# Local-attention layers of a four-layer model: weighted values moved behind the scores, the MLP's half unit widened to all rows, the rotation cut into queries and keys

## The chip, the cores and the metric

The kernel runs on one core of a Trainium2 chip, in one launch. The metric is the device time of that launch in microseconds (us).

## The reference, cut to what matters

Eight blocks update x of 16 sequences x 128 rows x 256 numbers, all float32: cross attention and a feed-forward block, four times. The change lies in the feed-forward block of the second layer. That is a small transformer of its own: two layers of windowed attention with an MLP, which run over each of the 16 sequences.

```
def _layer(x, wqkv, qs, ksc, wo, lg, lb, w1, b1, w2, b2):
    h = shift_token(x)
    q, k, v = split(h @ wqkv)              # 8 heads of 64
    q = l2norm(q) * qs; k = l2norm(k) * ksc
    q, k = rotary_xpos(q, k)
    o = local_attention(q, k, v)
    x = x + o @ wo
    h = layernorm(shift_token(x)) * lg + lb
    a, g = split(h @ w1 + b1)              # 682 each: five units of 128 and one of 42
    x = x + (a * gelu(g)) @ w2 + b2
```

A sequence is as long as the window, 128 rows, so it attends within itself, under a causal mask.

## The kernel before, in words

The function `local_layers` does both layers as one pipeline of 32 steps (16 sequences times 2 layers, N = 32). Each engine runs a list of pieces written by hand (the helper `rounds`): in round t every piece runs once, in the order of the list, on step t plus the offset that stands beside the piece. Offset 0 makes queries and keys of a step, -1 its scores, -2 its weighted values and output projection, -3 its MLP, -4 its result. Rounds 0 to 31 hold a rotation, rounds 3 to 34 an MLP. Each engine works through its own list strictly in order, and waits on semaphores inside the pieces.

TensorE's round before the change (L1760 to L1762 is the list): transposed weights (`turn_weights`, L1651), scores (L1635 adds the mask, L1640 multiplies), queries and keys (`product`, L1656, into psQ), values in (L1656, into psA), weighted values (`values`, L1679), the transpositions of the normed hidden rows and of the next step's rows (L1701, L1712, both into psA), the output projection (L1693, into the right half of psB), the MLP's first two pairs of hidden units (`hidden` 0 and 1, L1732, into psQ), the first pair of down products (`down` 0, L1744, into the left half of psB), unit 4 (`hidden` 2), the transposition of rotated queries and keys (`turn`, L1758), unit 5 (`hidden` 3), and the other two pairs of down products. Every float32 matmul shows as two instructions in the trace, a transposition as one.

Weighted values: each head is a matmul of 64 columns of the array, two heads side by side. Heads 0 to 3 go to psS, which the scores used, heads 4 to 7 to psB; ScalarE copies the two pieces to oT (L1793), 256 columns each. The last unit of the MLP has 42 hidden numbers, kept in the upper 64 partitions, so its down product runs on 64 rows of the array.

Norm and rotation: ScalarE squares psQ (L1787), VectorE sums each head (L1897) and clamps the sum (L1899), GpSimd raises it to -1/2 (L1596, once for queries and once for keys), VectorE multiplies psQ by it into qn (`norms`, L1915, again twice). Then VectorE multiplies qn by cosines (`cosines`, L1930) and GpSimd by sines with the halves of each head exchanged (`rotate`, L1611: two instructions, one for each half of the heads, each over queries and keys together). VectorE adds the two into qr (`rotated`, L1937). GpSimd then scales the weights of the step before (`scaled`, L1601, twice). VectorE's list around this point was: norms of the keys, cosines, output, products 0, rotated, products 1, shifted, products 2, normed. `output` (L1921) adds the output projection to Y and takes statistics (L1924); it releases a DMA on SP's queue (L1568) that shifts Y by one row; `shifted` (L1950) waits for that DMA. `products` j (L1945) multiplies a pair of hidden units by their gates (ScalarE, L1825) into hid; `down` waits for it pair by pair.

Of the kernel before, what the change touches and what calls it, by code (L numbers as in the profile page):

```python
# [21 lines left out]
P = 128  # L22
NB, S, D = 16, 128, 256
# [1467 lines left out]
def local_layers(nc, c, gate, loads):  # L1491
# [28 lines left out]
    with Phase(nc, "L1f") as ph:  # L1520
# [36 lines left out]
        @block.sync  # L1557
        def _(sp):
            def weights_in(s):
                if s.n < NB:  # L1560
                    c.load_in_rounds(sp, loads, s.n)

            def shift(s):
                if s.n == 0:
                    sp.wait_ge(s_one, 4)
                sp.wait_ge(s_x, s.n + 1)
                after(sp, s_ln, 2 * s.n - 2)
                sp.dma_start(ysh[1:P, s.p], Y[0:P - 1, own(s), P:D]).then_inc(s_sh[s.p], 16)  # L1568
            rounds([(weights_in, 0)])
            rounds([(shift, -2)])  # L1570

        @block.gpsimd
        def _(pool):
            nc.gpsimd.memset(hT[:, :, 1, 0:1], 0.0).then_inc(s_one, 1)
            nc.gpsimd.memset(root_c[:, :], -0.5).then_inc(s_one, 1)
            nc.gpsimd.memset(spark[:, :], 0.0).then_inc(s_one, 1)
            nc.gpsimd.memset(ysh[:, :, :], 0.0).then_inc(s_one, 1)
            pool.wait_ge(s_one, 4)
# [24 lines left out]

            def rotate(s):
                pool.wait_ge(s_qn, 2 * s.n + 2)
                pool.wait_ge(s_tab, TABLE_STEPS * (layer(s) + 1))
                after(pool, s_qr, s.n)
                to, of = (t[:, :].rearrange("p w h (i d) -> p w i h d", i=2) for t in (rot, qn))
                for i, o in ((0, 1), (1, 0)):
                    sin = sinT[:, layer(s), :, i * HALF:(i + 1) * HALF].unsqueeze(2).broadcast_to([P, 2, LH, HALF])  # L1610
                    nc.gpsimd.tensor_tensor(to[:, :, i], of[:, :, o], sin, ALU.mult).then_inc(s_rot, 1)  # L1611

            def hidden_root(s):
                one = slice(s.p, s.p + 1)
                pool.wait_ge(s_mvf, s.n + 1)
                after(pool, s_ln, 2 * s.n - 2)
                nc.gpsimd.tensor_scalar(vf[:, one], mvf[:, s.p, 1:2], 1e-5, None, ALU.add).then_inc(s_rf, 1)
                pool.wait_ge(s_rf, 2 * s.n + 1)
                nc.gpsimd.tensor_tensor(rf[:, one], vf[:, one], c.half[:, :], ALU.pow).then_inc(s_rf, 1)
            rounds([(row_roots, 4), (output_bias, -3), (at(roots, 0), 0), (at(roots, 1), 0), (rotate, 0), (at(scaled, 0), -1), (at(scaled, 1), -1),  # L1620
                    (hidden_root, -2)])

        @block.tensor
        def _(pe):
            spin(nc, c, psP[:, 0], 12)
            c.wait(pe, "L1f0")
            pe.wait_ge(s_one, 3)

            def scores(s):
                pe.wait_ge(s_qT, s.n + 1)  # L1630
                pe.wait_ge(s_kT, s.n + 1)
                after(pe, s_oT, 2 * s.n - 2)
# [36 lines left out]
            def values(s):  # L1669
                pe.wait_ge(s_exp, min(2 * s.n + 3, 2 * N))  # L1670
                pe.wait_ge(s_vx, s.n + 1)
                after(pe, s_done, s.n - 1)
                for k in range(4):
                    to = psS[:, 0] if k < 2 else psB[:, :]
                    for r in range(2):
                        if k == 0:
                            pe.wait_ge(s_pT1 if r else s_pT0, s.n + 1)
                        h = 2 * k + r
                        mm = nc.tensor.matmul(to[64 * r:64 * r + 64, (k % 2) * P:(k % 2 + 1) * P], v[:, s.n % 3, h * LD:(h + 1) * LD],  # L1679
                                              pT[:, r, k * P:(k + 1) * P], start=True, stop=True, skip_group_check=True)  # L1680
                    if k % 2:
                        mm.then_inc(s_pv, 1)

            def values_in(s):
                after(pe, s_ln, 2 * (s.n - 2))
                product(psA[:, :], s, 2, s_v)

            def output(s):
                pe.wait_ge(s_oT, 2 * s.n + 2)
# [7 lines left out]
            def turn_hidden(s):  # L1697
                pe.wait_ge(s_ln, 2 * s.n + 2)
                pe.wait_ge(s_vx, min(s.n + 4, N))
                for k in range(KC):  # L1700
                    mm = nc.tensor.transpose(psA[:, k * P:(k + 1) * P], hn[:, k * P:(k + 1) * P], c.ident)  # L1701
                mm.then_inc(s_TF, 1)

            def turn_in(s):
# [4 lines left out]
                after(pe, s_vx, s.n)  # L1709
                after(pe, s_ln, 2 * (s.n - 3))  # L1710
                for k in range(KC):
                    mm = nc.tensor.transpose(psA[:, D + k * P:D + (k + 1) * P], Y[:, own(s), k * P:(k + 1) * P], c.ident)  # L1712
# [23 lines left out]
            def down(s, j):  # L1736
# [3 lines left out]
                for i in range(2):  # L1740
                    u = 2 * j + i
                    pe.wait_ge(s_act, U * s.n + u + 1)
                    of = UPPER if u == U - 1 else slice(0, P)
                    mm = nc.tensor.matmul(psB[:, 0:D], hid[of, u], part(s, UNITS_AT + u * UNIT_GLU + 2 * D, D)[of],  # L1744
# [15 lines left out]
            rounds([(turn_weights, -2), (scores, -1), (queries_keys, 0), (values_in, 0), (values, -2), (turn_hidden, -3),  # L1760
# [5 lines left out]
        def _(act):  # L1766
            c.wait(act, "L1f0")
            act.wait_ge(s_one, 3)
# [64 lines left out]
            rounds([(turned_weights, -2), (at(exps, 0), -1), (at(squares, 0), 0), (at(exps, 1), -1), (at(squares, 1), 0), (values_in, 0), (outputs, -2), (affine, -3),  # L1833
# [3 lines left out]
        def _(dve):  # L1837
# [95 lines left out]
            def rotated(s):
                dve.wait_ge(s_rot, 2 * s.n + 2)
                dve.wait_ge(s_cos, s.n + 1)
                after(dve, s_qkT, 2 * s.n)
                nc.vector.tensor_tensor(qr[:, :], cosd[:, :], rot[:, :], ALU.add).then_inc(s_qr, 1)  # L1937
# [688 lines left out]
```

## Time and profile before

| | us |
|---|---|
| median of 3 runs | 1733.2 (1731.09 to 1735.5) |
| profiled execution, its own time | 1732.85 |
| span of the profiled execution | 1731.0 |
| mean granted TensorE clock | 0.991 of full speed |
| TensorE busy | 1650.6 (95%), its weight loads 1290.1 (75%) |
| VectorE busy | 1159.0 (67%) |
| ScalarE busy | 979.4 (57%) |
| GpSimd busy | 957.2 (55%) |

The local layers begin at 468 us of the span and end at about 1140. Busy time of TensorE is modelled from the start of each matmul and overlaps the next one, so idle moments shorter than about 0.3 us do not show as idle; they show in the distance between the starts of two groups.

### The profile page before, as it was taken

The numbers are of one execution on the slowest core, as the hardware profiler recorded it, in microseconds if no ns is written. First come the engines' busy times: TensorE is split into PE (matmuls) and PEld (weight loads), VectorE is DVE, ScalarE is ACT, GpSimd is POOL, SyncE is SP. The second block draws the span as 40 slices with busy tenths as digits, with TensorE's granted clock in tenths as the row PEclk, the third lists the DMA queues.
The fourth block names the chain that finished last, engine by engine and source line by source line (L and its number), as shares of the span: only waits on it lengthen the run. The fifth ranks groups of instructions, "written<-read, shape, count | busy, mean of one in ns | idle before, by whom it ended". The sixth has DMA issues, their size and how long they took to land. (4 is left out here: it accounts for less than half of the span.)

```text
span 1731.0 us, 38609 instructions
## 1 busy us (share of the span) xinstructions
PE 1650.6 (95%) x12068; PEld 1290.1 (75%) x12068; DVE 1159.0 (67%) x3398; ACT 979.4 (57%) x2745; POOL 957.2 (55%) x1182
## 2 busy tenths in 40 slices
PE   7999799989889999999999999989998999999998
PEld 4777488858647777777777777768886888977886
DVE  4787776637556666766667676547887476647875
ACT  4677445547435666656666656537773144437775
POOL 2356676558456555665555565323677244457762
PEclk9999899999999999999999999999998999999999
DMA  4333286565210000000000000012343455542200
GB/s 156 99 99 121 77 258 205 165 219 186 76 48 5 4 4 4 5 5 4 4 4 4 5 6 4 5 45 87 121 169 140 121 139 152 150 142 76 75 26 26
DMA packets 79670, 140.29 MB, mean 81 GB/s; under 512 B 11728, under 2 KB 61104, under 8 KB 77296
## 3 DMA queue, kind: packets, MB, share of 16 engines
q1 hardware_dynamic: 65744, 98.22, 18.7%
q0 software_dynamic: 13728, 39.60, 6.2%
q8 instruction: 103, 1.69, 0.4%
q14 instruction: 95, 0.78, 0.2%
HBM read 84.88 MB, written 50.82 MB: 78 GB/s over the span
## 5 line engine op out<-in xcount | busy, mean ns | idle before, releaser
L1596 POOL TENSOR_TENSOR L1f_rn<-L1f_ss,L1f_root_c 128x8 f32<-128x8 f32 x64 | 105.4, 1647 | 184.4 <-DVE L1f_ss L1899 181.9
L1732 PE MATMUL L1f_psQ<-L1f_xT,arena 128*128 128x128 f32 x1408 | 172.4, 275 | 0.9 <-ACT L1f_xT L1807 0.9
L1732 PEld LDWEIGHTS L1f_psQ<-L1f_xT,arena 128*128 128x128 f32 x1408 | 169.5, 192 | 4.4 <-ACT L1f_xT L1807 1.1
L1825 ACT ACTIVATE L1f_sg<-L1f_psQ,vec1f 128x128 f32<-128x128 f32 x192 | 63.4, 364 | 136.9 <-PE L1f_psQ L1732 136.8
L2130 POOL DMA_INDIRECT outs_L2f<-L2f_tiles_ys,L2f_tiles_spot x79 | 76.8, 972 | 106.1 <-DVE L2f_tiles_spot L2414 89.8
L1611 POOL TENSOR_TENSOR L1f_rot<-L1f_qn,L1f_sinT 128x512 f32<-128x512 f32 x64 | 113.3, 1789 | 28.9 <-DVE L1f_qn L1915 28.9
L1945 DVE SCALAR_TENSOR_TENSOR L1f_hid<-L1f_psQ,vec1f,L1f_sg 128x128 f32<-128x128 f32 x192 | 61.2, 346 | 90.3 <-ACT L1f_sg L1825 89.8
L1656 PE MATMUL L1f_psQ<-arena,L1f_hT 128*128 128x512 f32 x256 | 118.4, 605 | 0.6 <-ACT L1f_hT L1814 0.6
L1744 PE MATMUL L1f_psB<-arena,L1f_hid 128*128 128x256 f32 (+1 forms) x384 | 99.7, 388 | 0.0
L2130 POOL DMA_INDIRECT outs_L0f<-L0f_tiles_ys,L0f_tiles_spot x79 | 76.1, 964 | 41.7 <-ACT L0f_tiles_ys L2289 33.3
L1601 POOL TENSOR_TENSOR L1f_pr<-L1f_pr,L1f_rs 128x512 f32<-128x512 f32 x64 | 95.6, 1511 | 6.2 <-DVE L1f_rs L1909 6.2
L901 ACT ACTIVATE L3x_pr<-L3x_psS,L3x_nmx 128x128 f32<-128x128 f32 x256 | 74.4, 404 | 27.3 <-DVE L3x_nmx L1056 27.3
L1775 ACT ACTIVATE L1f_pr<-L1f_psS,L1f_mx 128x128 f32<-128x128 f32 x256 | 72.9, 372 | 29.4 <-DVE L1f_mx L1872 29.4
L350 POOL TENSOR_SCALAR var<-mv 128x1 f32<-128x1 f32 x80 | 18.6, 232 | 122.2 <-DVE mv L343 114.1
L2200 PE MATMUL L2f_tiles_psH<-L2f_tiles_xT,L2f_tiles_ws 128*128 128x128 f32 x632 | 83.9, 276 | 1.0 <-DVE L2f_tiles_xT L2390 0.6
L2205 PE MATMUL L0f_tiles_psH<-arena,L0f_tiles_xT 128*128 x316 | 82.9, 385 | 1.2 <-issue 0.8
L1656 PEld LDWEIGHTS L1f_psQ<-arena,L1f_hT 128*128 128x128 f32 x256 | 46.0, 189 | 50.5 <-issue 45.9
L901 ACT ACTIVATE L0x_pr<-L0x_psS,L0x_nmx 128x128 f32<-128x128 f32 x256 | 74.5, 407 | 15.1 <-DVE L0x_nmx L1056 14.9
L2227 PE MATMUL L2f_tiles_psY<-arena,L2f_tiles_aT 128*128 x316 | 81.1, 380 | 0.0
L901 ACT ACTIVATE L2x_pr<-L2x_psS,L2x_nmx 128x128 f32<-128x128 f32 x256 | 74.4, 404 | 8.7 <-DVE L2x_nmx L1056 8.5
L1897 DVE TENSOR_REDUCE L1f_ss<-L1f_sq 128x8 f32<-128x512 f32 x64 | 43.9, 686 | 52.7 <-ACT L1f_sq L1787 52.7
L2200 PEld LDWEIGHTS L2f_tiles_psH<-L2f_tiles_xT,L2f_tiles_ws 128*128 128x128 f32 x632 | 76.9, 192 | 2.2 <-issue 1.2
(533 smaller groups left out, 4651.7 us busy)
## 6 DMA issues: line engine op xcount, KB each, us to landing
L0f_tiles_xs<-rows_L0f SPq DMA_DIRECT2D x79, 144.0 KB
L2f_tiles_xs<-rows_L2f SPq DMA_DIRECT2D x79, 144.0 KB, 2.4
arena<-in_w_L2f SPq DMA_DIRECT2D x8, 1120.0 KB, 5.8
arena<-in_w_L1f SPq DMA_DIRECT2D x8, 1088.0 KB, 7.3
L1x_got<-outs_L0f SPq DMA_DIRECT2D x16, 512.0 KB, 3.7
L3x_got<-outs_L2f SPq DMA_DIRECT2D x16, 512.0 KB, 3.4
arena<-in_w_L0f SPq DMA_DIRECT2D x8, 768.0 KB, 4.7
rows_L0f<-zero SPq DMA_DIRECT2D x31, 144.0 KB
```

Of the source, the lines that this page charges most:

```text
L901: ins = nc.scalar.activation(pr[:, s.p, g, j * P:(j + 1) * P], psS[:, g, j * P:(j + 1) * P], ACT.Exp, bias=nmx[:, s.p, 4 * g + j:4 * g + j ...
L1596: nc.gpsimd.tensor_tensor(rn[:, s.p, h], ss[:, s.p, h], root_c[:, 0:LH], ALU.pow).then_inc(s_rn, 1)
L1601: nc.gpsimd.tensor_tensor(a, a, rs[:, s.p, 4 * r:4 * r + 4].unsqueeze(2).broadcast_to([P, 4, P]), ALU.mult).then_inc(s_scaled, 1)
L1611: nc.gpsimd.tensor_tensor(to[:, :, i], of[:, :, o], sin, ALU.mult).then_inc(s_rot, 1)
L1656: mm = nc.tensor.matmul(out, hT[:, s.p, k], part(s, k * 3 * INNER + j * INNER, INNER), start=(k == 0), stop=(k == KC - 1))
L1732: mm = nc.tensor.matmul(out, w, xT[:, k], start=(k == 0), stop=(k == KC - 1), skip_group_check=True)
L1744: mm = nc.tensor.matmul(psB[:, 0:D], hid[of, u], part(s, UNITS_AT + u * UNIT_GLU + 2 * D, D)[of], start=(u == 0), stop=(u == U - 1), skip_ ...
L1775: ins = nc.scalar.activation(pr[:, s.p, r, k * P:(k + 1) * P], psS[:, r, k * P:(k + 1) * P], ACT.Exp, bias=mx[:, s.p, h:h + 1])
L2130: nc.gpsimd.indirect_dma_start(r.outs, bass.IndirectOffsetOnAxis(spot[:, t % YR:t % YR + 1], 0), ys[:, t % YR], None).then_inc(r.s_out[t % ...
L2200: mm = nc.tensor.matmul(psH[:, t % 2, m * P:(m + 1) * P], ws[:, t % 2, k * W + m * P:k * W + (m + 1) * P], xT[:, t % 2, k * P:(k + 1) * P] ...
L2205: mm = nc.tensor.matmul(psH[:, t % 2, 0:W], xT[:, t % 2, k * P:(k + 1) * P], c.arena[:, bass.ds(cols[t] + (first + k * W), W)], start=(k = ...
L2227: mm = nc.tensor.matmul(psY[:, t % 2, 0:D], aT[:, t % 2, i * P:(i + 1) * P], c.arena[:, bass.ds(cols[t] + (first + 2 * W + i * D), D)], st ...
```

## The change

TensorE's `values` runs right behind `scores` and writes all eight heads to one bank, psP[:, 0], which the transposed weights have left by then. ScalarE copies it to oT in one instruction of 512 columns, placed between the two halves of the exponentials and ahead of the squares. The two transpositions into psA move to psP[:, 1]. The last unit's down product uses all 128 rows: its lower 64 rows of hid are set to zero once, and the matching rows of the weights are zeros already. Rotation, cosines and the sum are cut into a queries part (w = 0) and a keys part (w = 1), and VectorE's list is rearranged: cosines 0, rotated 0, cosines 1, output, rotated 1, and only then products 0. VectorE's copy of transposed weights moves to the front of its list. The diff, cut to its core (waits that only follow the new counts are left out):

```
@@ gpsimd
+            nc.gpsimd.memset(hid[LOWER, U - 1], 0.0).then_inc(s_one, 1)
...
-            def rotate(s):
-                pool.wait_ge(s_qn, 2 * s.n + 2)
+            def rotate(s, w):
+                pool.wait_ge(s_qn, 2 * s.n + w + 1)
...
                 for i, o in ((0, 1), (1, 0)):
-                    sin = sinT[:, layer(s), :, i * HALF:(i + 1) * HALF].unsqueeze(2).broadcast_to([P, 2, LH, HALF])
-                    nc.gpsimd.tensor_tensor(to[:, :, i], of[:, :, o], sin, ALU.mult).then_inc(s_rot, 1)
+                    sin = sinT[:, layer(s), w, i * HALF:(i + 1) * HALF].unsqueeze(1).broadcast_to([P, LH, HALF])
+                    nc.gpsimd.tensor_tensor(to[:, w, i], of[:, w, o], sin, ALU.mult).then_inc(s_rot, 1)
...
-            rounds([..., (at(roots, 1), 0), (rotate, 0), (at(scaled, 0), -1), (at(scaled, 1), -1),
+            rounds([..., (at(roots, 1), 0), (at(rotate, 0), 0), (at(rotate, 1), 0), (at(scaled, 0), -1), (at(scaled, 1), -1),
@@ tensor
             def values(s):
-                pe.wait_ge(s_exp, min(2 * s.n + 3, 2 * N))
                 pe.wait_ge(s_vx, s.n + 1)
-                after(pe, s_done, s.n - 1)
                 for k in range(4):
-                    to = psS[:, 0] if k < 2 else psB[:, :]
...
-                        mm = nc.tensor.matmul(to[64 * r:64 * r + 64, (k % 2) * P:(k % 2 + 1) * P], v[:, s.n % 3, h * LD:(h + 1) * LD],
+                        mm = nc.tensor.matmul(psP[64 * r:64 * r + 64, 0, k * P:(k + 1) * P], v[:, s.n % 3, h * LD:(h + 1) * LD],
                                               pT[:, r, k * P:(k + 1) * P], start=True, stop=True, skip_group_check=True)
-                    if k % 2:
-                        mm.then_inc(s_pv, 1)
+                mm.then_inc(s_pv, 1)
...
             def down(s, j):
...
-                    of = UPPER if u == U - 1 else slice(0, P)
-                    mm = nc.tensor.matmul(psB[:, 0:D], hid[of, u], part(s, UNITS_AT + u * UNIT_GLU + 2 * D, D)[of],
+                    mm = nc.tensor.matmul(psB[:, 0:D], hid[:, u], part(s, UNITS_AT + u * UNIT_GLU + 2 * D, D),
...
             def turn(s):
-                after(pe, s_pT0, s.n - 1)
-                after(pe, s_pT1, s.n - 1)
+                after(pe, s_oT, s.n - 1)
+                after(pe, s_xT, s.n - 2)
+                pe.wait_ge(s_hT, min(s.n + 2, N))
...
-                pe.wait_ge(s_qr, s.n + 1)
                 for w in range(2):
+                    pe.wait_ge(s_qr, 2 * s.n + w + 1)
...
-            rounds([(turn_weights, -2), (scores, -1), (queries_keys, 0), (values_in, 0), (values, -2), (turn_hidden, -3),
+            rounds([(turn_weights, -2), (scores, -1), (values, -2), (queries_keys, 0), (values_in, 0), (turn_hidden, -3),
@@ scalar
             def outputs(s):
                 after(act, s_out, s.n)
-                for i, of in enumerate((psS[:, 0], psB[:, :])):
-                    act.wait_ge(s_pv, 2 * s.n + i + 1)
-                    nc.scalar.activation(oT[:, 2 * i:2 * i + 2].rearrange("p k t -> p (k t)"), of[:, 0:2 * P], ACT.Copy).then_inc(s_oT, 1)
+                act.wait_ge(s_pv, s.n + 1)
+                nc.scalar.activation(oT[:, :].rearrange("p k t -> p (k t)"), psP[:, 0], ACT.Copy).then_inc(s_oT, 1)
...
-            rounds([(turned_weights, -2), (at(exps, 0), -1), (at(squares, 0), 0), (at(exps, 1), -1), (at(squares, 1), 0), (values_in, 0), (outputs, -2), (affine, -3),
+            rounds([(turned_weights, -2), (at(exps, 0), -1), (outputs, -2), (at(squares, 0), 0), (at(exps, 1), -1), (at(squares, 1), 0), (values_in, 0), (affine, -3),
@@ vector
-            rounds([(row_stats, 4), (results, -4), (turned_weights, -2), (at(tops, 0), -1), (at(tops, 1), -1), (at(squares, 0), 0),
+            rounds([(turned_weights, -2), (row_stats, 4), (results, -4), (at(tops, 0), -1), (at(tops, 1), -1), (at(squares, 0), 0),
                     (at(weight_sums, 0), -1), (at(squares, 1), 0), (at(norms, 0), 0), (at(weight_sums, 1), -1), (sums, -1),
-                    (at(norms, 1), 0), (cosines, 0), (output, -2), (at(products, 0), -3), (rotated, 0),
+                    (at(norms, 1), 0), (at(cosines, 0), 0), (at(rotated, 0), 0), (at(cosines, 1), 0), (output, -2), (at(rotated, 1), 0), (at(products, 0), -3),
                     (at(products, 1), -3), (shifted, -2), (at(products, 2), -3), (normed, -2), (rows, 2)])
```

## Rows read from the trace of the kernel before

**Rows 1.** Windows view: busy PE, PEld, DVE, ACT, POOL; clock, DMA share, GB/s.

```profile
780.00:800.00 20.00, 20.00 (x133) 14.91 (x132) 13.10 (x28) 12.30 (x29) 11.43 (x10) 1.00 0.02 4
```

**Rows 2.** Timeline of TensorE over one round: start us, duration us, group, idle before.

```profile
782.26 1.09 PE L1651 MATMUL L1f_psP<-consts,L1f_pr 128*128 128x128 f32 x8
783.72 1.16 PE L1640 MATMUL L1f_psS<-L1f_kT,L1f_qT 64*128 64x128 f32 x16
784.81 3.70 PE L1656 MATMUL L1f_psQ<-arena,L1f_hT 128*128 128x512 f32 x8
788.34 1.88 PE L1656 MATMUL L1f_psA<-arena,L1f_hT 128*128 128x512 f32 x4
790.15 0.66 PE L1679 MATMUL L1f_psS<-L1f_pT,L1f_v 128*64 128x128 f32 x8
...
791.18 0.44 PE L1701 MATMUL L1f_psA<-consts,L1f_hn 128*128 128x128 f32 x2
...
791.73 1.99 PE L1693 MATMUL L1f_psB<-arena,L1f_oT 128*128 128x256 f32 x8
793.56 3.73 PE L1732 MATMUL L1f_psQ<-L1f_xT,arena 128*128 128x128 f32 x32
797.13 1.03 PE L1744 MATMUL L1f_psB<-arena,L1f_hid 128*128 128x256 f32 x4
798.00 1.05 PE L1732 MATMUL L1f_psQ<-L1f_xT,arena 128*128 128x128 f32 x8
...
800.21 2.09 PE L1744 MATMUL L1f_psB<-arena,L1f_hid 128*128 128x256 f32 x8
802.23 0.33 PE L1651 MATMUL L1f_psP<-consts,L1f_pr 128*128 128x128 f32 x1
```

**Rows 3.** Timeline of ScalarE, same round: the second copy of the weighted values.

```profile
791.29 0.39 ACT L1793 ACTIVATE L1f_oT<-L1f_psB 128x256 f32<-128x256 f32 x1
```

**Rows 4.** Timeline of GpSimd, same round.

```profile
781.91 0.72 POOL L1590 TENSOR_TENSOR L1f_Y<-L1f_Y,vec1f 128x256 f32<-128x256 f32 x1 [1.45 <-DVE L1f_hn L1959]
788.49 3.35 POOL L1596 TENSOR_TENSOR L1f_rn<-L1f_ss,L1f_root_c 128x8 f32<-128x8 f32 x2 [5.85 <-DVE L1f_ss L1899]
792.74 3.55 POOL L1611 TENSOR_TENSOR L1f_rot<-L1f_qn,L1f_sinT 128x512 f32<-128x512 f32 x2 [0.90 <-DVE L1f_qn L1915]
796.25 3.02 POOL L1601 TENSOR_TENSOR L1f_pr<-L1f_pr,L1f_rs 128x512 f32<-128x512 f32 x2
```

**Rows 5.** Timeline of VectorE, same round.

```profile
791.97 0.69 DVE L1915 TENSOR_TENSOR L1f_qn<-L1f_psQ,L1f_rn 128x512 f32<-128x512 f32 x1 [0.15 <-POOL L1f_rn L1596]
792.70 1.23 DVE L1930 TENSOR_TENSOR L1f_cosd<-L1f_qn,L1f_cosT 128x1024 f32<-128x1024 f32 x1
793.84 0.42 DVE L1921 TENSOR_TENSOR L1f_Y<-L1f_psB,L1f_Y 128x256 f32<-128x256 f32 x1
794.29 0.29 DVE L1924 BATCH_NORM_STATS2 L1f_st<-L1f_Y 128x6 f32<-128x128 f32 x1
796.34 0.61 DVE L1945 SCALAR_TENSOR_TENSOR L1f_hid<-L1f_psQ,vec1f,L1f_sg 128x128 f32<-128x128 f32 x2 [1.75 <-ACT L1f_sg L1825]
796.86 1.51 DVE L1937 TENSOR_TENSOR L1f_qr<-L1f_cosd,L1f_rot 128x1024 f32<-128x1024 f32 x1
```

**Rows 6.** Lines L1611, L1601, L1937 all through: duration in ns min/median/max, first and last start.

```profile
L1611 POOL TENSOR_TENSOR L1f_rot<-L1f_qn,L1f_sinT x64: 1261/1790/2314, 480.5 to 1094.6; 128x512 f32<-128x512 f32 x64
...
L1601 POOL TENSOR_TENSOR L1f_pr<-L1f_pr,L1f_rs x64: 1029/1042/2026, 500.4 to 1109.3; 128x512 f32<-128x512 f32 x64
...
L1937 DVE TENSOR_TENSOR L1f_qr<-L1f_cosd,L1f_rot x32: 1224/1541/2049, 484.1 to 1096.4; 128x1024 f32<-128x1024 f32 x32
```

**Rows 7.** DMA view of 780 to 800 us, 40 slices of 0.5 us, GB/s.

```profile
GB/s 0 0 0 0 0 0 0 0 0 33 0 0 0 0 0 0 0 0 0 16 0 0 0 0 0 0 0 0 0 0 0 19 22 23 22 22 22 2 0 0
```

**Rows 8.** TensorE's timeline in round 32, with the idle time before.

```profile
1106.30 1.03 PE L1679 MATMUL L1f_psS<-L1f_pT,L1f_v 128*64 128x128 f32 x8 [1.95 <-ACT L1f_pr L1775]
```

**Rows 9.** Windows view right behind that, columns as in rows 1.

```profile
1106.40:1109.80 3.40, 3.40 (x21) 2.64 (x22) 1.45 (x3) 2.59 (x9) 1.49 (x2) 0.51 0.00 0
```

More of the change, by code:

```diff
@@ L1564, in shift @@
                 if s.n == 0:
-                    sp.wait_ge(s_one, 4)
+                    sp.wait_ge(s_one, 5)
                 sp.wait_ge(s_x, s.n + 1)
@@ L1577, in _ @@
             nc.gpsimd.memset(ysh[:, :, :], 0.0).then_inc(s_one, 1)
-            pool.wait_ge(s_one, 4)
+            pool.wait_ge(s_one, 5)
             def row_roots(s):
@@ L1602, in scaled @@
                                         ALU.mult).then_inc(s_scaled, 1)
-            def rotate(s):
-                pool.wait_ge(s_qn, 2 * s.n + 2)
+            def rotate(s, w):
+                pool.wait_ge(s_qn, 2 * s.n + w + 1)
                 pool.wait_ge(s_tab, TABLE_STEPS * (layer(s) + 1))
-                after(pool, s_qr, s.n)
+                after(pool, s_qr, 2 * s.n - 1 + w)
                 to, of = (t[:, :].rearrange("p w h (i d) -> p w i h d", i=2) for t in (rot, qn))
                 for i, o in ((0, 1), (1, 0)):
-                    sin = sinT[:, layer(s), :, i * HALF:(i + 1) * HALF].unsqueeze(2).broadcast_to([P, 2, LH, HALF])
-                    nc.gpsimd.tensor_tensor(to[:, :, i], of[:, :, o], sin, ALU.mult).then_inc(s_rot, 1)
+                    sin = sinT[:, layer(s), w, i * HALF:(i + 1) * HALF].unsqueeze(1).broadcast_to([P, LH, HALF])
+                    nc.gpsimd.tensor_tensor(to[:, w, i], of[:, w, o], sin, ALU.mult).then_inc(s_rot, 1)
             def hidden_root(s):
@@ L1619, in hidden_root @@
                 nc.gpsimd.tensor_tensor(rf[:, one], vf[:, one], c.half[:, :], ALU.pow).then_inc(s_rf, 1)
-            rounds([(row_roots, 4), (output_bias, -3), (at(roots, 0), 0), (at(roots, 1), 0), (rotate, 0), (at(scaled, 0), -1), (at(scaled, 1), -1),
+            rounds([(row_roots, 4), (output_bias, -3), (at(roots, 0), 0), (at(roots, 1), 0), (at(rotate, 0), 0), (at(rotate, 1), 0), (at(scaled, 0), -1), (at(scaled, 1), -1),
                     (hidden_root, -2)])
@@ L1626, in _ @@
             c.wait(pe, "L1f0")
-            pe.wait_ge(s_one, 3)
+            pe.wait_ge(s_one, 2)
             def scores(s):
@@ L1631, in scores @@
                 pe.wait_ge(s_kT, s.n + 1)
-                after(pe, s_oT, 2 * s.n - 2)
                 after(pe, s_exp, 2 * s.n)
@@ L1678, in values @@
                         h = 2 * k + r
-                        mm = nc.tensor.matmul(to[64 * r:64 * r + 64, (k % 2) * P:(k % 2 + 1) * P], v[:, s.n % 3, h * LD:(h + 1) * LD],
+                        mm = nc.tensor.matmul(psP[64 * r:64 * r + 64, 0, k * P:(k + 1) * P], v[:, s.n % 3, h * LD:(h + 1) * LD],
                                               pT[:, r, k * P:(k + 1) * P], start=True, stop=True, skip_group_check=True)
-                    if k % 2:
-                        mm.then_inc(s_pv, 1)
+                mm.then_inc(s_pv, 1)
             def values_in(s):
-                after(pe, s_ln, 2 * (s.n - 2))
+                after(pe, s_vx, s.n)
                 product(psA[:, :], s, 2, s_v)
             def output(s):
-                pe.wait_ge(s_oT, 2 * s.n + 2)
+                pe.wait_ge(s_oT, s.n + 1)
                 after(pe, s_x, s.n)
@@ L1698, in turn_hidden @@
                 pe.wait_ge(s_ln, 2 * s.n + 2)
-                pe.wait_ge(s_vx, min(s.n + 4, N))
+                pe.wait_ge(s_pT1, min(s.n + 2, N))
                 for k in range(KC):
-                    mm = nc.tensor.transpose(psA[:, k * P:(k + 1) * P], hn[:, k * P:(k + 1) * P], c.ident)
+                    mm = nc.tensor.transpose(psP[:, 1, k * P:(k + 1) * P], hn[:, k * P:(k + 1) * P], c.ident)
                 mm.then_inc(s_TF, 1)
@@ L1708, in turn_in @@
                     pe.wait_ge(s_done, s.n - NB + 1)
-                after(pe, s_vx, s.n)
-                after(pe, s_ln, 2 * (s.n - 3))
+                after(pe, s_pT1, s.n - 2)
+                after(pe, s_kT, s.n - 1)
                 for k in range(KC):
-                    mm = nc.tensor.transpose(psA[:, D + k * P:D + (k + 1) * P], Y[:, own(s), k * P:(k + 1) * P], c.ident)
+                    mm = nc.tensor.transpose(psP[:, 1, D + k * P:D + (k + 1) * P], Y[:, own(s), k * P:(k + 1) * P], c.ident)
                 mm.then_inc(s_T, 1)
@@ L1767, in _ @@
             c.wait(act, "L1f0")
-            act.wait_ge(s_one, 3)
+            act.wait_ge(s_one, 4)
             def exps(s, r):
@@ L1780, in turned_weights @@
                 act.wait_ge(s_pt, 2 * s.n + 1)
-                after(act, s_pv, 2 * s.n)
+                after(act, s_pv, s.n)
                 nc.scalar.activation(pT[:, 0], psP[:, 0], ACT.Copy).then_inc(s_pT0, 1)
@@ L1790, in outputs @@
                 after(act, s_out, s.n)
-                for i, of in enumerate((psS[:, 0], psB[:, :])):
-                    act.wait_ge(s_pv, 2 * s.n + i + 1)
-                    nc.scalar.activation(oT[:, 2 * i:2 * i + 2].rearrange("p k t -> p (k t)"), of[:, 0:2 * P], ACT.Copy).then_inc(s_oT, 1)
+                act.wait_ge(s_pv, s.n + 1)
+                nc.scalar.activation(oT[:, :].rearrange("p k t -> p (k t)"), psP[:, 0], ACT.Copy).then_inc(s_oT, 1)
             def values_in(s):
                 act.wait_ge(s_v, s.n + 1)
-                after(act, s_pv, 2 * (s.n - 2))
+                after(act, s_pv, s.n - 2)
                 nc.scalar.activation(v[:, s.n % 3], psA[:, :], ACT.Copy).then_inc(s_vx, 1)
@@ L1806, in affine @@
                 for k in range(KC):
-                    ins = nc.scalar.activation(xT[:, k], psA[:, k * P:(k + 1) * P], ACT.Identity, scale=column(s, k), bias=column(s, KC + k))
+                    ins = nc.scalar.activation(xT[:, k], psP[:, 1, k * P:(k + 1) * P], ACT.Identity, scale=column(s, k), bias=column(s, KC + k))
                 ins.then_inc(s_xT, 1)
@@ L1812, in rows @@
                 after(act, s_v, s.n - 1)
-                nc.scalar.activation(hT[:, s.p, 0], psA[:, D:D + P], ACT.Copy)
-                nc.scalar.activation(hT[:, s.p, 1, 1:P], psA[:, D + P:2 * D - 1], ACT.Copy).then_inc(s_hT, 1)
+                nc.scalar.activation(hT[:, s.p, 0], psP[:, 1, D:D + P], ACT.Copy)
+                nc.scalar.activation(hT[:, s.p, 1, 1:P], psP[:, 1, D + P:2 * D - 1], ACT.Copy).then_inc(s_hT, 1)
             def gelu_table(s):
@@ L1876, in turned_weights @@
                 dve.wait_ge(s_pt, 2 * s.n + 2)
-                after(dve, s_pv, 2 * s.n)
+                after(dve, s_pv, s.n)
                 nc.vector.tensor_copy(pT[:, 1], psP[:, 1]).then_inc(s_pT1, 1)
@@ L1911, in norms @@
             def norms(s, w):
-                after(dve, s_rot, 2 * s.n)
-                after(dve, s_cos, s.n)
+                if s.n > 0:
+                    dve.wait_ge(s_rot, 4 * s.n - 2 + 2 * w)
+                    dve.wait_ge(s_cos, 2 * s.n - 1 + w)
                 dve.wait_ge(s_rn, 2 * s.n + w + 1)
@@ L1924, in output, with cosines, rotated @@
                 nc.vector.bn_stats(st[:, s.p, 0:6], Y[:, own(s), 0:P]).then_inc(s_st, 1)
-            def cosines(s):
-                dve.wait_ge(s_qn, 2 * s.n + 2)
-                after(dve, s_qr, s.n)
+            def cosines(s, w):
+                dve.wait_ge(s_qn, 2 * s.n + w + 1)
+                after(dve, s_qr, 2 * s.n - 1 + w)
                 dve.wait_ge(s_tab, TABLE_STEPS * (layer(s) + 1))
-                nc.vector.tensor_tensor(cosd[:, :], qn[:, :], cosT[:, layer(s)].unsqueeze(2).broadcast_to([P, 2, LH, LD]),
+                nc.vector.tensor_tensor(cosd[:, w], qn[:, w], cosT[:, layer(s), w].unsqueeze(1).broadcast_to([P, LH, LD]),
                                         ALU.mult).then_inc(s_cos, 1)
[L1933 to L1937, printed above, removed]
+            def rotated(s, w):
+                dve.wait_ge(s_rot, 4 * s.n + 2 * w + 2)
+                dve.wait_ge(s_cos, 2 * s.n + w + 1)
+                after(dve, s_qkT, 2 * s.n - 1 + w)
+                nc.vector.tensor_tensor(qr[:, w], cosd[:, w], rot[:, w], ALU.add).then_inc(s_qr, 1)
             def products(s, j):
```

## The prediction, made before the changed kernel ran

> **What bounds the kernel now.** I read the windows view first, then TensorE's timeline over one round, then those of the engines that feed it. In the middle of the layers TensorE is busy 20.00 of 20.00 us at full clock, while the others have 7 us or more to spare [rows 1]: a round costs what TensorE's list costs, and 802.23 - 782.26 = 19.97 us is one round [rows 2]. So the question is what the list loses between its groups, and whether work moved on the other engines comes late for it.
>
> The distances between groups show the losses [rows 2]. 32 matmuls of 128 columns take 797.13 - 793.56 = 3.57, or 0.11 each; four of 256 columns take 0.87, or 0.217 each; 512 columns are put at 0.433. Against these paces: values in take 1.81 for 4 x 0.433 = 1.73, a loss of 0.08 on the way into matmuls of 64 columns; the weighted values 1.03 for 8 pairs of 0.11, a loss of 0.15; the four transpositions behind them 0.55 for 0.44, a loss of 0.11; the output projection 1.83 for 1.74, a loss of 0.09, as it begins at 791.73, right when the second copy ends at 791.68 [rows 3]. The last eight down products, two of them on 64 rows, take 802.23 - 800.21 = 2.02 for 1.74, a loss of 0.28.
>
> **What the change takes from TensorE's list.** Weighted values right behind scores: the switch from 64 rows goes straight to 64 columns, so the 0.08 and the 0.11 go, and the 0.15 stays. The copy to oT is done several us before the output projection, so the 0.09 goes. The unit on 128 rows: the 0.28 goes, and about 0.06 at the transposition behind it (0.33 against 0.27 for the others, an estimate). Together 0.62, call it 0.63 a round, at most 0.7 and at least 0.35 if the unit's loss is not the switch. Over 32 rounds: 20.2 us.
>
> Costed at nothing: one memset; VectorE's copy of the weights ahead of the result; and ScalarE's one copy (two of 0.39 before [rows 3]), which lies under the product of the queries, 3.53 / 2 = 1.8 us [rows 2]. Without that cover it would cost up to 0.8 a round.
>
> **What the change makes late.** On VectorE the first products now stand behind all of the rotation, and `down` 0 waits for them. I count from the first matmul of queries and keys, 784.81. The weighted values move ahead of that point, so `down` 0, before at 797.13 (12.32), is wanted at 12.32 - 1.03 - 0.08 - 0.11 - 0.09 = 11.01.
>
> The chain that leads there is not shortened by the change. Both powers on GpSimd end at 788.49 + 3.35, which is 7.03 [rows 4]; the keys' norm runs from 7.16 to 7.85 [rows 5]. Before, the products then only waited for their gates and began at 11.53, and the sum of the rotation came after them [rows 5]. Now cosines 0, rotated 0, cosines 1, output and rotated 1 come first.
>
> How long that takes depends on whether VectorE and GpSimd run beside each other. The trace says that they don't. GpSimd's two rotations take 3.55 together, but one alone takes 1.26 [rows 4, 6]: the first, beside the cosines, takes 2.3. The scaling takes 1.03, and 2.02 beside the sum [rows 6]. The sum takes 1.22 alone, 1.51 when it starts 0.61 behind a scaling, and 2.05 at worst [rows 5, 6]: it stands still until the scaling is over (796.25 + 1.03 = 797.28; 798.37 - 1.22 = 797.15). So one waits for the other to within 0.13 us of its end. This is a rule of the Trainium skill too ("SBUF — State Buffer", section "Who interferes with whom"): a VectorE instruction with two inputs in SBUF and a GpSimd instruction that reads SBUF hold one port in turns, whole instructions long. It speaks against this change: by it the sum comes to 1780, and without it to 1725 (both worked out below from rows).
>
> GpSimd's rotation becomes four instructions of 256 elements. None stands in the trace. The nearest of that size with two inputs takes 0.72 [rows 4]; half of 1.26 would be 0.63, half of the mean 1.79 would be 0.90 [rows 6]. I take 0.73 and keep 0.63 and 0.90. VectorE's halves I put at 0.69, what a product of that size takes [rows 5] (half of 1.23 would be 0.61). Each turn then costs its time less 0.13: 0.56 for VectorE, 0.60 for GpSimd, 0.91 for a scaling.
>
> In order: queries' rotation (two instructions) 7.07 to 8.49; cosines 0 to 9.05; keys' rotation, first, to 9.65; rotated 0 to 10.21; second to 10.81; cosines 1 to 11.37; here GpSimd's scaling gets in, to 12.28, while VectorE does output and statistics (0.42 and 0.29 [rows 5], hidden by it); rotated 1 to 12.84; the first product to 13.11 (it starts 0.08 before that end, as the output starts at 793.84 before the cosines end at 793.93, and takes 0.35, a little over half of 0.61). TensorE sees it 0.05 later, as it saw the copy [rows 3], and loads weights that nothing hides, 0.10 (the loss of the output projection): 13.26. **The stall is 13.26 - 11.01 = 2.25 us a round**; with 0.63 for the rotation 1.86, with 0.90 it is 2.94. It exists in rounds 3 to 31, which hold a rotation and an MLP: 29 x 2.25 = 65.3 us.
>
> Behind the stall: the transposition of the rotated rows, at 15 or later, finds them ready at 12.84. Output is added at 11.7 and no longer at 9.45 (794.26), and SP's shift goes out with it. Its traffic ends about 4.3 us after the issue (slices 31 to 37, 795.5 to 799 [rows 7]), so near 16.1; statistics and the last products wait behind it on VectorE until about 17.1, and unit 4's down product is wanted at 13.26 + 3.08 + 0.87 = 17.2 [rows 2]. That just holds; a cost of 0 to 0.3 a round. GpSimd's scalings end near 14, and the transposed weights are wanted after 18.
>
> TensorE's clock: behind an idle time of 1.95 us its granted clock stood at 0.51 of full speed, the 1.2 GHz level, for 3.4 us [rows 8, 9]. Each such stretch loses 1.7 us. The rounds have an idle time of 2.25 now, in an otherwise full list; the row is one case, behind a list that was running empty. Between no round and half of them; I take four: 6.8 us.
>
> The first three rounds wait for the rotation, and its halves end earlier: -2 (between -4 and 1, estimated from 3.55 [rows 4]). In the last rounds the weighted values no longer wait for exponentials, 1.95 with the clock behind it [rows 8, 9]: -2.5 (between 0 and -3.6).
>
> **Sum**, against the profiled execution's own time of 1732.85 (the median of the runs is 1733.2, no difference that counts): 1732.85 - 20.2 + 65.3 + 6.8 - 2 - 2.5 = 1780.25, so **1780**.
>
> **Rivals.**
> The other side: the halves run beside each other. Place: rotated 0 to products 0. Then cosines 0 end at 8.58, rotated 0 at 9.30, cosines 1 at 9.91, output and statistics at 10.56, rotated 1 at 11.17, the product at 11.44, and the stall is 0.58: 1732.85 - 20.2 + 16.8 - 4.5 = 1725. With rotations of 0.90 it is 1733, with no stall 1708. It decides the sign where the stall falls under 24.7 / 29 = 0.85. For it: a half may slip between two turns of the other engine. Against it: the median of the 64 rotations lies between the short and the long ones, so each pair has one that was slowed [rows 6].
> The clock falls in half of the rounds: 14 x 1.7 = 24 in place of 6.8, so 1797. For it: the idle time is longer than that of [rows 8]. Against it: TensorE is otherwise full.
> The unit on 128 rows brings nothing, because the 0.34 is not the switch of rows: the change doesn't do what it says there. 32 x 0.34 = 10.9 more: 1791. Against it: the loss stands at those two matmuls alone.
>
> **How the numbers follow.** Forecast 0.60 (own range 1762 to 1800), other side 0.22, clock 0.12, unit 0.06. A measurement tells 0.3%, 5 us, from no change. Slower by more: forecast, clock and unit, 0.78. The other side is faster at 1708 to 1728 (0.15) and the same at 1728 to 1738 (0.07). The range 1728 to 1802 leaves out 0.15 below and some 0.04 above.
>
> **What would show it.** In the changed profile: an idle time of about 2 us before `down` 0 in every round, put down to VectorE's products; no loss at the last down product and behind the weighted values; GpSimd's half rotations lengthened where cosines and sums run; a round of about 21.6 us. A round under 19.97 would prove the forecast wrong; so would products that don't wait for the rotation's sum.

## The result: 1807.7 us, 4.4% slower, and the profile after

| | before | after |
|---|---|---|
| median, 8 runs each | 1732.4 us | 1807.7 us |
| ratio, 95% interval | | 1.0442 [1.0423, 1.0461] |
| profiled execution, its own time | 1732.85 | 1809.27 |
| mean granted TensorE clock | 0.991 | 0.975 |

The direction was forecast, 1780, and the range ended at 1802: 47 us were expected and 75 came. TensorE's timeline of the changed kernel, two rounds one after the other, the counterpart of [rows 2]:

```profile
778.01 3.70 PE L1656 MATMUL L1f_psQ<-arena,L1f_hT 128*128 128x512 f32 x8
...
785.43 3.73 PE L1728 MATMUL L1f_psQ<-L1f_xT,arena 128*128 128x128 f32 x32
791.12 1.10 PE L1739 MATMUL L1f_psB<-arena,L1f_hid 128*128 128x256 f32 x4 [1.96 <-DVE L1f_hid L1941]
792.06 1.05 PE L1728 MATMUL L1f_psQ<-L1f_xT,arena 128*128 128x128 f32 x8
792.95 1.04 PE L1754 MATMUL L1f_psP<-consts,L1f_qr 128*128 128x128 f32 x8
...
794.27 1.90 PE L1739 MATMUL L1f_psB<-arena,L1f_hid 128*128 128x256 f32 x8
796.09 1.07 PE L1651 MATMUL L1f_psP<-consts,L1f_pr 128*128 128x128 f32 x8
...
812.70 1.46 PE L1739 MATMUL L1f_psB<-arena,L1f_hid 128*128 128x256 f32 x4 [1.92 <-DVE L1f_hid L1941]
813.96 1.92 PE L1728 MATMUL L1f_psQ<-L1f_xT,arena 128*128 128x128 f32 x8
815.66 1.56 PE L1754 MATMUL L1f_psP<-consts,L1f_qr 128*128 128x128 f32 x8
```

Look at the two rows of `down` 0 with their idle time, put down to VectorE's products, and then at what follows each. In the first round eight matmuls of a hidden unit take 1.05, as before; in the second the same eight take 1.92. The windows view has these two rounds whole, then the wait of the second and the stretch behind it (columns as in [rows 1]):

```profile
774.46:796.09 21.63, 19.67 (x132) 14.97 (x131) 14.05 (x30) 11.91 (x28) 11.30 (x11) 1.00 0.01 4
796.09:819.32 23.23, 21.31 (x131) 16.62 (x131) 14.60 (x31) 11.90 (x28) 11.51 (x12) 0.93 0.01 4
810.00:812.70 2.70, 0.79 (x8) 0.62 (x7) 2.67 (x6) 0.62 (x2) 2.70 (x3) 1.00 0.01 2
...
813.30:816.70 3.40, 3.40 (x16) 3.23 (x15) 0.80 (x4) 0.37 (x1) 0.22 (x1) 0.50 0.05 14
```

A round of 21.63 us at full clock is what the forecast said (21.6). The other sort takes 23.23: behind the wait the granted clock is 0.50, the 1.2 GHz level, for 3.4 us. By the starts of the transposed weights, rounds 3 to 31 are 10 of 21.6, 18 of 23.2 to 23.3, and round 3 with 26.1.

The engines behind the wait, in the first of these rounds: GpSimd's timeline, then VectorE's, the counterparts of [rows 4, 5].

```profile
785.04 3.69 POOL L1612 TENSOR_TENSOR L1f_rot<-L1f_qn,L1f_sinT 128x256 f32<-128x256 f32 x4
788.68 2.93 POOL L1602 TENSOR_TENSOR L1f_pr<-L1f_pr,L1f_rs 128x512 f32<-128x512 f32 x2
```

```profile
785.81 1.18 DVE L1926 TENSOR_TENSOR L1f_cosd<-L1f_qn,L1f_cosT 128x512 f32<-128x512 f32 x1
787.09 1.04 DVE L1933 TENSOR_TENSOR L1f_qr<-L1f_cosd,L1f_rot 128x512 f32<-128x512 f32 x1
788.06 1.21 DVE L1926 TENSOR_TENSOR L1f_cosd<-L1f_qn,L1f_cosT 128x512 f32<-128x512 f32 x1
789.19 0.41 DVE L1917 TENSOR_TENSOR L1f_Y<-L1f_psB,L1f_Y 128x256 f32<-128x256 f32 x1
789.64 0.29 DVE L1920 BATCH_NORM_STATS2 L1f_st<-L1f_Y 128x6 f32<-128x128 f32 x1
789.85 0.87 DVE L1933 TENSOR_TENSOR L1f_qr<-L1f_cosd,L1f_rot 128x512 f32<-128x512 f32 x1
790.64 1.11 DVE L1941 SCALAR_TENSOR_TENSOR L1f_hid<-L1f_psQ,vec1f,L1f_sg 128x128 f32<-128x128 f32 x4
...
794.23 0.29 DVE L1946 BATCH_NORM_STATS2 L1f_st<-L1f_ysh 128x6 f32<-128x128 f32 x1 [2.48 <-DMA L1f_ysh<-L1f_Y]
```

Cosines and sums of half the size take 0.87 to 1.21 where 0.69 was reckoned for each alone: by the theory the rest is waiting for GpSimd's turn, which the experiments try. Counted from 778.01, they end at 8.98, 10.12, 11.26 and 12.71 (forecast 9.05, 10.21, 11.37, 12.84), the first down product starts at 13.11 (13.26), and the shifted rows are there at 16.2 (16.1); the last two pairs of down products start without idle time.

### The profile page after: what moved, and what is told of

It reads as the page before. It is cut to its first block and busy times, and to the rows that moved or that the text cites. A ratio compares the mean times of both kernels' runs of the same rounds, so it can differ in the third digit from the quotient of the medians.

```text
span 1807.4 us, 38770 instructions
## 1 busy us (share of the span) xinstructions
PE 1669.5 (92%) x12068; PEld 1324.4 (73%) x12068; DVE 1193.2 (66%) x3462; ACT 965.9 (53%) x2713; POOL 956.2 (53%) x1247
## 5 line engine op out<-in xcount | busy, mean ns | idle before, releaser
L1728 PEld LDWEIGHTS L1f_psQ<-L1f_xT,arena 128*128 128x128 f32 x1408 | 184.8, 206 | 5.3 <-ACT L1f_xT L1802 1.1
L1728 PE MATMUL L1f_psQ<-L1f_xT,arena 128*128 128x128 f32 x1408 | 187.8, 290 | 0.9 <-ACT L1f_xT L1802 0.9
L1739 PE MATMUL L1f_psB<-arena,L1f_hid 128*128 128x256 f32 x384 | 98.7, 394 | 56.5 <-DVE L1f_hid L1941 56.5
L1739 PEld LDWEIGHTS L1f_psB<-arena,L1f_hid 128*128 128x128 f32 x384 | 67.3, 192 | 69.5 <-issue 61.2
L1612 POOL TENSOR_TENSOR L1f_rot<-L1f_qn,L1f_sinT 128x256 f32<-128x256 f32 x128 | 117.8, 951 | 0.0
```

Of the source, the lines that this page charges most:

```text
L1612: nc.gpsimd.tensor_tensor(to[:, w, i], of[:, w, o], sin, ALU.mult).then_inc(s_rot, 1)
L1728: mm = nc.tensor.matmul(out, w, xT[:, k], start=(k == 0), stop=(k == KC - 1), skip_group_check=True)
L1739: mm = nc.tensor.matmul(psB[:, 0:D], hid[:, u], part(s, UNITS_AT + u * UNIT_GLU + 2 * D, D), start=(u == 0), stop=(u == U - 1), skip_group ...
```

## The experiments

The theory after the result: the late products cost 2.2 us a round, by turns of two engines at one port, and nearly two rounds of three pay 1.65 us on top, by the clock that falls behind the wait. Rivals: the 1.65 belongs to SP's late transfer; halves are slow instructions by themselves; the weighted values, not the rotation, are to blame.

**Filling the wait.**

```
 down(s, 0):
+    if s.n < N - 3:
+        spin(nc, c, psP[:, 0], 10)
     after(pe, s_done, s.n)
```

> The changed kernel with ten matmuls of 512 columns (bf16, into a bank that nobody reads) between the MLP's second pair of hidden units and its first down product, in the 29 rounds that have a rotation: TensorE works where it waited. Clock theory: the wait itself stays, 2.25 us a round, but the granted clock no longer falls behind it, so the rounds of 23.25 us become 21.6 and about 19 x 1.65 = 31 us go: 1776. Rival, late transfer: the long rounds come from SP's shift, for which VectorE now waits 2.5 us a round, and TensorE's filling changes nothing: 1807 or a little more.

Measured: 1778.2, ratio to before 1.0269 [1.0248, 1.0291]. TensorE's timeline (nine of the ten fillers have a record), VectorE's, and a windows row of this kernel:

```profile
793.24 3.73 PE L1728 MATMUL L1f_psQ<-L1f_xT,arena 128*128 128x128 f32 x32
797.03 2.11 PE L336 MATMUL L1f_psP<-causal,ident 128*128 128x512 bf16 x9
798.97 1.05 PE L1741 MATMUL L1f_psB<-arena,L1f_hid 128*128 128x256 f32 x4
```

```profile
802.02 0.29 DVE L1948 BATCH_NORM_STATS2 L1f_st<-L1f_ysh 128x6 f32<-128x128 f32 x1 [2.48 <-DMA L1f_ysh<-L1f_Y]
```

```profile
790.00:810.00 20.00, 19.89 (x135) 15.10 (x136) 12.77 (x27) 10.40 (x25) 10.88 (x11) 1.00 0.02 4
```

All rounds but round 3 take 21.6 now, and 30 us are gone with work that nobody needs. VectorE still waits 2.48 us for the transfer, as in the change; so the 1.65 us were the clock's. What is left over the kernel before, 46 us, has 4.5 of round 3 in it (below); without its term for the clock the forecast had 41.

**Cosines from PSUM.** This kernel leaves the rotation's cosine part of q and k out of its result; TensorE's `values_in` also waits until the cosines have read psA (not shown).

```
 def cosines(s, w):
     dve.wait_ge(s_qn, 2 * s.n + w + 1)
+    dve.wait_ge(s_vx, s.n + 1)
...
-    nc.vector.tensor_tensor(cosd[:, w], qn[:, w], cosT[...], ALU.mult)
+    nc.vector.tensor_tensor(cosd[:, w], psA[:, :].rearrange("p (h d) -> p h d", h=LH), cosT[...], ALU.mult)
```

> The changed kernel with the cosines multiplied into psA (a PSUM bank of the same shape) in place of qn, so VectorE's cosines have one input in SBUF; the output then leaves out the rotation's cosine part of q and k. Turn-taking theory: cosines and GpSimd's rotation run beside each other, the half rotations shorten from 3.67 us a round to about 3.3, the first product ends near 12.15 instead of 13.1 after the first matmul of queries and keys, TensorE's wait falls from 2.25 to 1.3 us: about 1745 to 1765, by how often the clock still falls. Rival, slow halves: instructions of half the size are just slow whatever VectorE reads, nothing changes: 1807.

Measured: 1749.9, 1.0109 [1.0089, 1.013]. VectorE's, GpSimd's and TensorE's timelines:

```profile
781.84 0.68 DVE L1928 TENSOR_TENSOR L1f_cosd<-L1f_psA,L1f_cosT 128x512 f32<-128x512 f32 x1
782.61 1.00 DVE L1935 TENSOR_TENSOR L1f_qr<-L1f_cosd,L1f_rot 128x512 f32<-128x512 f32 x1
783.53 0.68 DVE L1928 TENSOR_TENSOR L1f_cosd<-L1f_psA,L1f_cosT 128x512 f32<-128x512 f32 x1
...
784.78 0.96 DVE L1935 TENSOR_TENSOR L1f_qr<-L1f_cosd,L1f_rot 128x512 f32<-128x512 f32 x1
```

```profile
780.95 3.25 POOL L1612 TENSOR_TENSOR L1f_rot<-L1f_qn,L1f_sinT 128x256 f32<-128x256 f32 x4
```

```profile
786.15 1.10 PE L1740 MATMUL L1f_psB<-arena,L1f_hid 128*128 128x256 f32 x4 [1.04 <-DVE L1f_hid L1943]
```

With one input in PSUM the same cosines take 0.68 each, beside GpSimd, while the sums, which still have two inputs in SBUF, keep 1.00 and 0.96. The half size is not slow; two inputs in SBUF against GpSimd are. Rounds are 20.7, and the idle time of 1.04 that is left lowered the clock in no round.

**Products behind the first sum.** VectorE's list (the whole edit):

```
-(at(rotated, 0), 0), (at(cosines, 1), 0), (output, -2), (at(rotated, 1), 0), (at(products, 0), -3),
+(at(rotated, 0), 0), (at(products, 0), -3), (at(cosines, 1), 0), (output, -2), (at(rotated, 1), 0),
```

> The changed kernel with VectorE's first products moved behind the first sum of the rotation (cosines 0, rotated 0, products 0, cosines 1, output, rotated 1). Order theory: the wait before the first down product goes altogether (the product ends near 10.6 us after the first matmul of queries and keys, wanted at 11.0), but output is still added at 11.7, SP's shift lands 4.3 us later, the statistics wait for it on VectorE with unit 4's product behind them, and a wait of about 2 us opens before unit 4's down product: 1785 to 1800. Rival, one cause: the list's order around the products is all that was lost, and about 1712 is left.

Measured: 1810.4, 1.0469 [1.0438, 1.05], worse than both expectations; rounds of 22.5. VectorE's timeline, then TensorE's (two places of neighbouring rounds):

```profile
787.85 0.29 DVE L1946 BATCH_NORM_STATS2 L1f_st<-L1f_ysh 128x6 f32<-128x128 f32 x1 [2.99 <-DMA L1f_ysh<-L1f_Y]
...
803.34 0.61 DVE L1941 SCALAR_TENSOR_TENSOR L1f_hid<-L1f_psQ,vec1f,L1f_sg 128x128 f32<-128x128 f32 x2
...
805.30 0.41 DVE L1917 TENSOR_TENSOR L1f_Y<-L1f_psB,L1f_Y 128x256 f32<-128x256 f32 x1
```

```profile
788.66 1.13 PE L1739 MATMUL L1f_psB<-arena,L1f_hid 128*128 128x256 f32 x4 [1.16 <-DVE L1f_hid L1941]
...
805.81 0.45 PE L1739 MATMUL L1f_psB<-arena,L1f_hid 128*128 128x256 f32 x1 [1.51 <-issue]
```

The wait before unit 4 came, 1.16 where about 2 was expected. But the first down product waits too, though its products end at 803.95: `down` 0 also waits for s_x, the sum of the output projection that shares its bank, and that ends at 805.71. The trace names no releaser there ("issue"); the wait stands in the code, and the times fit it. I had left this wait out of the theory. Two idle times of 1.5 and 1.2 us, 4.2 us apart, lowered the clock in none of the rounds 3 to 31.

**Output and products early.** Cosines 0, output, rotated 0, products 0, cosines 1, rotated 1:

```
-(at(rotated, 0), 0), (at(cosines, 1), 0), (output, -2), (at(rotated, 1), 0), (at(products, 0), -3),
+(output, -2), (at(rotated, 0), 0), (at(products, 0), -3), (at(cosines, 1), 0), (at(rotated, 1), 0),
```

> The changed kernel with VectorE's order cosines 0, output, rotated 0, products 0, cosines 1, rotated 1. Order theory: the first product ends near 10.6 us after the first matmul of queries and keys, wanted at 11.0; output is added at 9.4 and its shift lands at 13.7, in time for unit 4; the keys' sum ends near 12.9, wanted at 13.2. No wait of TensorE is left, a round is 19.34 us: 1706 to 1716, faster than both kernels. Rival, split too costly: the two engines' turns leave the sum of the keys late and TensorE waits at the transposition of the rotated rows, about 1 us a round: 1735 to 1745.

Measured: 1736.0, 1.0023 [1.0011, 1.0035]: the rival's time, and 72 us less than the change by the order of a list alone. Rounds are 20.2. VectorE's, GpSimd's and TensorE's timelines:

```profile
796.93 1.00 DVE L1926 TENSOR_TENSOR L1f_cosd<-L1f_qn,L1f_cosT 128x512 f32<-128x512 f32 x1
798.03 1.35 DVE L1933 TENSOR_TENSOR L1f_qr<-L1f_cosd,L1f_rot 128x512 f32<-128x512 f32 x1
```

```profile
795.90 2.93 POOL L1602 TENSOR_TENSOR L1f_pr<-L1f_pr,L1f_rs 128x512 f32<-128x512 f32 x2
```

```profile
798.73 1.37 PE L1754 MATMUL L1f_psP<-consts,L1f_qr 128*128 128x128 f32 x8
799.96 0.71 PE L1728 MATMUL L1f_psQ<-L1f_xT,arena 128*128 128x128 f32 x4
```

The keys' sum takes 1.35, ends at 799.38, and the transposition stretches from 0.87 to 1.23. But it is not the split that holds it: it is GpSimd's scaling, which got both of its turns first (held back further below). I had let it in once.

**Three parts of the change alone.** The unit on the kernel before; the split rotation with VectorE's new order on the kernel before; the change without the split and that order. In each, VectorE's copy of the transposed weights keeps the place it has in the kernel that the run starts from.

```
 unit alone:       hid[of, u] -> hid[:, u], its weights likewise, one memset
 rotation alone:   rotate, cosines, rotated by w; VectorE's order of the change from the cosines on
 without split:    the change, with rotate, cosines, rotated and VectorE's order of before from the cosines on
```

> The kernel before with the last unit's down product on all 128 rows alone. Switch theory: the loss of 0.28 us at the two matmuls on 64 rows and 0.06 behind them goes, 32 x 0.34 = 11 us: 1721. Rival, other loss: the distance has another cause (the unit's late product, the end of the round), nothing changes: 1732.

> The kernel before with the rotation split and VectorE's list of the change, and nothing else. Late-product theory: the first product ends near 13.1 us after the first matmul of queries and keys and the first down product, wanted at 12.3 here, waits some 0.95 us a round: 29 x 0.95 - 2 = 25 us, about 1757; an idle time this short does not lower the clock. Rival, fair trade: the earlier sum of the rotation pays for the later products: 1728 to 1735.

> The changed kernel with the rotation, the cosines, the sum and VectorE's list of before (one piece each, products ahead of the sum); values, copy and unit as changed. Late-product theory: no wait before the first down product; the sum of the rotation ends 13.6 us after the first matmul of queries and keys and the transposition, wanted at 12.8, waits 0.8 to 0.9 us: a round of 20.2, about 1733 to 1740. Rival, values: the loss comes from the weighted values moved ahead, and about 1800 is left.

Measured: unit alone 1724.4, 0.9963 [0.9951, 0.9976]; rotation alone 1753.7, 1.0122 [1.0103, 1.0142]; without the split 1743.6, 1.0064 [1.0047, 1.0081]. TensorE's timelines, in this order, and for the last VectorE's:

```profile
797.68 1.89 PE L1744 MATMUL L1f_psB<-arena,L1f_hid 128*128 128x256 f32 x8
799.49 1.06 PE L1652 MATMUL L1f_psP<-consts,L1f_pr 128*128 128x128 f32 x8
```

```profile
784.15 1.10 PE L1744 MATMUL L1f_psB<-arena,L1f_hid 128*128 128x256 f32 x4 [0.60 <-DVE L1f_hid L1946]
```

```profile
785.38 1.07 PE L1754 MATMUL L1f_psP<-consts,L1f_qr 128*128 128x128 f32 x8 [0.79 <-DVE L1f_qr L1932]
```

```profile
783.19 2.04 DVE L1932 TENSOR_TENSOR L1f_qr<-L1f_cosd,L1f_rot 128x1024 f32<-128x1024 f32 x1 [0.71 <-POOL L1f_rot L1612]
```

The unit's down products take 1.81 where they took 2.02 [rows 2]; a round is 0.23 shorter, not 0.34. The rotation alone waits for the products, with the weighted values where they were. The change without the split waits for the rotation's sum: with the weighted values gone from between, TensorE reaches the transposition sooner than the chain does, and the sum takes 2.04 there, 1.51 in [rows 5]. Its rounds are 20.4, not 20.2, and the time lies above its expected range; but it is 12 us over the kernel before, not 75: the weighted values are not what cost the rest. Each of these orders moves the wait, none has room for it.

**Scaling held back.** The second list above, and in GpSimd's `scaled`:

```
     pool.wait_ge(s_rs, s.n + 1)
+    pool.wait_ge(s_qr, min(2 * s.n + 4, 2 * N))
```

> The kernel with output and first products early (cosines 0, output, rotated 0, products 0, cosines 1, rotated 1), and GpSimd's scaling held back until the keys' sum of the same round is done. Turn-taking theory: the scaling no longer takes the port between the keys' cosines and their sum; cosines 1 take 0.69 and the sum 0.69, the sum ends near 12.7 us after the first matmul of queries and keys, wanted at 13.2, and the 0.6 to 0.7 us that TensorE waits at the transposition go: a round of 19.5, 1712 to 1720. Rival, scaling late: held back, it ends behind the start of the next round and the transposed weights wait: 1735 or more.

Measured: 1720.2, 0.993 [0.991, 0.9951], faster than both kernels by a little, rounds of 19.7. GpSimd's and VectorE's timelines:

```profile
792.99 2.04 POOL L1603 TENSOR_TENSOR L1f_pr<-L1f_pr,L1f_rs 128x512 f32<-128x512 f32 x2 [2.59 <-DVE L1f_qr L1934]
```

```profile
792.15 0.69 DVE L1934 TENSOR_TENSOR L1f_qr<-L1f_cosd,L1f_rot 128x512 f32<-128x512 f32 x1
```

The scaling now waits for the keys' sum, and that takes 0.69 where it took 1.35.

**Products ahead of both sums.** The same, with products 0 one place earlier:

```
-(output, -2), (at(rotated, 0), 0), (at(products, 0), -3),
+(output, -2), (at(products, 0), -3), (at(rotated, 0), 0),
```

> The kernel with the scaling held back, and the first products one place earlier (cosines 0, output, products 0, rotated 0, cosines 1, rotated 1). In the run before it the first down product still waited 0.2 us for its product, and the queries' sum stood still for half a microsecond until GpSimd's keys' rotation was over. Turn-taking theory: the products (one input in PSUM) fit into that time for nothing, the sums end where they ended, the wait goes: a round of 19.45 to 19.5, 29 x 0.25 = 7 us less than 1720: 1711 to 1716. Rival, list: the products push both sums back by their 0.6 us and the transposition of the keys waits instead: 1720 or more.

Measured: 1709.9, 0.9874 [0.9858, 0.9891], the fastest. TensorE's and VectorE's timelines:

```profile
788.03 3.73 PE L1729 MATMUL L1f_psQ<-L1f_xT,arena 128*128 128x128 f32 x32
791.60 1.03 PE L1740 MATMUL L1f_psB<-arena,L1f_hid 128*128 128x256 f32 x4
```

```profile
791.38 0.68 DVE L1934 TENSOR_TENSOR L1f_qr<-L1f_cosd,L1f_rot 128x512 f32<-128x512 f32 x1
791.98 0.68 DVE L1927 TENSOR_TENSOR L1f_cosd<-L1f_qn,L1f_cosT 128x512 f32<-128x512 f32 x1
792.75 0.69 DVE L1934 TENSOR_TENSOR L1f_qr<-L1f_cosd,L1f_rot 128x512 f32<-128x512 f32 x1
```

The first down product follows at its own pace, and both sums and the keys' cosines take 0.68 to 0.69 once GpSimd has nothing at the port. Rounds are 19.43: TensorE's list as the change wanted it.

## Why the prediction was wrong

**The losses between groups: right, a little large.** 0.63 a round was forecast; the run without waits has 19.97 - 19.43 = 0.54. The unit gave 0.23, not 0.34: its down products take 1.81, 0.21 less and not 0.28, and the transposition behind them 0.90 where it took 0.93 (by the groups' starts), 0.03 and not 0.06. 32 x 0.54 = 17 us, not 20.

**The late products: right in place and size.** The wait is 791.12 - 785.43 - 3.57 = 2.12, with 0.07 more in the first matmul 2.19, for 2.25. The turn-taking that it was built on is shown by the cosines from PSUM and by the scaling held back. It was right for the sum of this list; in the list with output and products early the same reckoning missed one turn of the scaling.

**The clock: this is the step that failed.** "Between no round and half of them; I take four: 6.8 us". The clock fell behind this wait in 18 of the rounds 3 to 31, 18 x 1.65 = 30 us, and once more in round 3. The price of one fall was right (1.7), the count was not. I discounted the only row that showed such a wait [rows 8] because the list ran empty around it; a full list around the wait did not keep the clock up in these rounds. The rival that took this mechanism stopped at 14 rounds and 1797, under what was measured.

**Round 3: not seen.** It takes 26.1. TensorE's timeline there:

```profile
526.14 1.57 PE L1676 MATMUL L1f_psP<-L1f_pT,L1f_v 128*64 128x128 f32 x14 [2.38 <-DVE L1f_pT L1873]
```

The weighted values now stand so early that they need VectorE's copy of the transposed weights, which in that round stands behind the list of the round before. 4.5 us over the other 21.6, the clock's fall behind it included. The forecast had costed this move of the copy at nothing.

**First and last rounds** gained 1.8 and 2.4 us (by the starts of the transposed weights, so their share of the shorter list is in it), where 2 and 2.5 were forecast.

Together, with the shorter list counted in rounds 3 to 31 alone, 29 x 0.54 = 15.7: 1732.85 - 15.7 + 29 x 2.19 + 29.7 + 4.5 - 4.2 = 1810.7. The profiled execution took 1809.27; 1.4 us stay without a place. Against the forecast, the clock's 29.7 for 6.8 is the step that took the time out of the range; round 3 adds 4.5 and the smaller gain of the list some 3.

Why the clock fell in 18 rounds and stayed in 10 was not tried and stays open. The length of the wait does not tell: the 18 waited 1.92 to 1.96 us, the 10 waited 1.92 to 2.17, and in the run with products behind the first sum 2.44 us in round 3 lowered nothing.

## What to carry to other kernels

When the bound engine's list gets shorter in one place, list every wait behind that place again with the new time at which it is wanted; a chain on other engines that just fitted becomes the bound, and each reordering only chooses where it shows. Where VectorE reads two inputs in SBUF beside GpSimd, reckon their turns as one queue, and hold back by a wait what is not urgent there: that took 16 us off here. A wait of TensorE of some two microseconds is to be priced with the fall of its clock, here three quarters of its own length on top in 18 of 28 rounds; filling it with idle matmuls brought 30 us back, removing it, by VectorE's order and the scaling held back, 98.

## What the runs showed of the hardware that was not expected

Idle times of 1.9 to 2.0 us of TensorE inside an otherwise full list were followed by the 1.2 GHz level for 3.4 us in 18 of 28 rounds; an idle time of 1.04 a round, or two of 1.5 and 1.2, in none of the rounds 3 to 31. Two waiting engines took the port in strict turns: cosines, rotation, sum, rotation, with ends foretold to 0.13 us. That a VectorE instruction escapes the turns with one input in PSUM (0.68 us against 1.18 and 1.21) agrees with the Trainium skill ("SBUF — State Buffer", section "Who interferes with whom"): a VectorE instruction with at most one SBUF input, outside the 2-port perf modes, does not contend with GpSimd.
